# A decoder layer on one core: the context is projected during self attention instead of ahead of it

**Trace summary.** One profiled execution on the slowest core, in us unless ns is written; L12 is line 12 of the kernel. 1 busy time (PEld: TensorE's weight loads), 2 busy tenths in 40 slices (PEclk: granted clock), 3 DMA queues, 4 the chain that ended last, 5 costly groups with the idle time before them and its releaser, 6 DMA issues.

```text
span 618.5 us, 11793 instructions
## 1 busy us (share of the span) xinstructions
PE 548.6 (89%) x4161; PEld 309.3 (50%) x4161; DVE 454.1 (73%) x1290; ACT 371.8 (60%) x682; POOL 126.9 (21%) x296
## 2 busy tenths in 40 slices
PE   4975888886888899999999999997999999999994
PEld 4753656654656455454544445463444444544441
DVE  2978777774776987887888788766567677776754
ACT  3542877785777788988888888874232242243220
POOL 1543123442335413202022020210010000000000
PEclk9977899997999999999999999998999999999998
DMA  8888868885532205153341509400522522413510
GB/s 186 212 187 207 194 131 180 186 183 175 135 71 63 60 20 123 45 103 72 72 103 39 117 19 161 105 1 14 193 87 65 179 68 84 159 51 105 155 35 17
DMA packets 45228, 67.43 MB, mean 109 GB/s; under 512 B 6450, under 2 KB 32218, under 8 KB 42458
## 3 DMA queue, kind: packets, MB, share of 16 engines
q1 hardware_dynamic: 42898, 62.55, 42.1%
q0 software_dynamic: 1280, 3.67, 2.0%
q10 hardware_dynamic: 992, 0.46, 0.3%
HBM read 55.39 MB, written 11.27 MB: 108 GB/s over the span
## 4 chain that ended last, share of the span: by engine, by line
PE 44%; issue 29%; ACT 14%; DVE 7%; DMA 4%; POOL 1%; SPq 0%; DVEq 0%; POOLq 0%; ACTq 0%
PE banks L772 14%; PE banks L753 9%; ACT q_region L1078 9%; PE banks L736 9%; ACT p_region L1067 3%; PE banks L788 3%; ACT o_t L1073 2%; DMA qks_d<-kc_region 2%; PE banks L798 1%; PE banks L756 1%; DMA kc_region<-in_ctx 1%; PE banks L810 1%; PE banks L782 1%; DVE kc_region L1200 1%; DVE row_max L1242 1%
## 5 line engine op out<-in xcount | busy, mean ns | idle before, releaser
L1067 ACT ACTIVATE p_region<-banks 128x512 f32<-128x512 f32 (+1 forms) x384 | 194.8, 566 | 47.6 <-PE banks L756 24.3
L1242 DVE TENSOR_REDUCE row_max<-banks 128x1 f32<-128x512 f32 x256 | 160.6, 682 | 32.9 <-PE banks L736 32.9
L1237 DVE CUSTOM_DVE_ANT_0 banks<-banks,mask_qk 128x256 f32<-128x256 f32 (+1 forms) x256 | 84.7, 386 | 35.4 <-PE banks L736 32.3
L753 PE MATMUL banks<-q_region,kc_region 128*128 128x256 bf16 x512 | 96.8, 272 | 6.1 <-ACT p_region L1067 5.8
L1135 ACT ACTIVATE kc_region<-banks 128x512 f32<-128x512 f32 x64 | 38.2, 597 | 104.2 <-PE banks L965 104.2
L736 PE MATMUL banks<-kc_region,q_region 96*128 96x512 bf16 x256 | 97.5, 381 | 0.9 <-DVE row_max L1242 0.9
L1423 DVE TENSOR_TENSOR kc_region<-kc_region,banks 128x512 f32<-128x512 f32 x64 | 44.0, 687 | 43.8 <-PE banks L968 31.1
L1078 ACT CAST q_region<-banks 32x1024 bf16<-32x1024 f32 x64 | 64.3, 1005 | 16.8 <-PE banks L782 15.6
L753 PEld LDWEIGHTS banks<-q_region,kc_region 128*128 128x128 bf16 x512 | 47.7, 98 | 45.2 <-ACT p_region L1067 17.6
L772 PE MATMUL banks<-p_region,v_cross 128*9 128x256 f32 x1024 | 67.3, 381 | 0.0
L953 PE MATMUL banks<-kc_region,ks_region 128*128 128x512 f32 x128 | 65.2, 593 | 0.0
(11 more groups left out here) (149 smaller groups left out, 768.5 us busy)
## 6 DMA issues: line engine op xcount, KB each, us to landing
kc_region<-wt_d SPq DMA_DIRECT2D x128, 128.0 KB, 3.0
kc_region<-kc_d SPq DMA_DIRECT2D x24, 384.0 KB
q_region<-qks_d SPq DMA_DIRECT2D x72, 64.0 KB
ks_region<-qks_d SPq DMA_DIRECT2D x24, 192.0 KB
q_region<-qc_d SPq DMA_DIRECT2D x72, 64.0 KB
qks_d<-kc_region SPq DMA_DIRECT2D x16, 192.0 KB, 5.5
kc_d<-prep_region SPq DMA_DIRECT2D x8, 384.0 KB, 8.7
kc_region<-in_k_plain SPq DMA_DIRECT2D x3, 896.0 KB
```

The costliest lines, as they stand in the source:

```text
L753: mm = nc.tensor.matmul(bank[:, at:at + qs], k_stack[:, n, h, kt * P:(kt + 1) * P], q_stack[:, n, h, 0:qs], start=True, stop=not k.masked)
L1067: nc.scalar.activation(probs[k.name][:, g % 2, h % G, at:at + size], pass2_bank(x, fill)[:, 0:size], ACT.Exp).then_inc(s.p_ready, 1)
L1237: red = nc.vector.tensor_tensor_reduce(out=scores, in0=scores, in1=mask_qk[:].rearrange("p n k -> p (n k)")[:, 0:keys], scale=-1.0, scalar ...
L1242: red = nc.vector.tensor_reduce(row_max[:, j, h:h + 1], pass1_bank(x, fill)[:, at:at + keys], AX_X, ALU.max, negate=True)
```

**Starting point.**

| what | before |
|---|---|
| median of 3 runs | 622.67 us (618.76 to 627.32) |
| the profiled execution, its span | 620.27 us, 618.5 us |
| PE, DVE, ACT, POOL busy | 89%, 73%, 60%, 21% of the span |
| 8 to 50 us: PE, DVE, ACT busy | 36.00, 31.74, 20.91 of 42 us |
| one batch of self attention (98.2 to 116.4 us): PE, DVE, ACT, POOL busy | 14.84, 13.01, 14.24, 8.00 of 18.20 us |
| granted clock of PE from 8 to 50, 50 to 62, 62 to 80, 80 to 98.2 us | 0.92, 0.64, 0.86, 1.00 |

**Task.**

```python
def self_attn(x, W_qkv, W_out):
    q, k, v = split(x @ W_qkv)
    attn = softmax(q @ k.T / sqrt(8) + alibi)      # per head, causal
    return (attn @ v) @ W_out
def cross_attn(query, ctx, Wq, bq, Wk, bk, Wv, bv, Wo, bo):
    Q, K, V = query @ Wq + bq, ctx @ Wk + bk, ctx @ Wv + bv
    return (softmax(Q @ K.T / sqrt(8)) @ V) @ Wo + bo
def experts(x, classifier_w, bias, gate_up, down):
    w = top6_of(softmax(x @ classifier_w.T) + bias) # weights of 40 experts, 8 of them identity
    return x * w_identity + sum_e w[e] * (silu(x @ Wg[e].T) * (x @ Wu[e].T)) @ Wd[e].T
x = layernorm(x + self_attn(x)); x = layernorm(x + cross_attn(x, ctx)); x = layernorm(x + experts(x))
```

**Change tried.** The preparation stage is for x alone, with two banks each for the turned x, for queries with keys and for values. ACT writes the high part of queries and keys, and DVE takes the rest straight from the bank. All eight batches of x and of their parts have buffers of their own, so that self attention takes the residual from the loaded x and doesn't load it again. During self attention of a batch its context is loaded (two buffers), turned (t = 2), projected to keys (t = 11) and to values (t = 12), all in the shared bank; GpSimd splits the keys in steps 3 and 7 of the next batch. The order of loads and stores follows.

```diff
+            def load_context(b):
+                after(sp, c_turned, b - 1)
+                sp.dma_start(c_in[b % 2], c_rows[b]).then_inc(c_loaded[b % 2], 16)
...
+            load_context(0)
             for dst, src in laters:
                 sp.dma_start(dst, src).then_inc(w_loaded, 16)
             for b in range(B):
                 store_qk(b)
-                if b == 1:
-                    load_self(0, 0)
-                elif b == 3:
-                    load_alibi(1)
-                elif b == 5:
-                    load_self(1, 1)
-            for b in range(2):
-                store_kc(b)
-            load_alibi(2)
-            load_self(2, 2)
...
+                if b < NBUF:
+                    sp.wait_ge(qk_stored, 16 * N_QK_STORES * (b + 1))
+                    load_self(b, b % NBUF)
+                if b + 1 < NBUF:
+                    load_alibi(b + 1)
+            load_context(1)
+            sp.wait_ge(qk_stored, 16 * N_QK_STORES * B)
+
+            for b in range(B):
+                if b and b + 2 < B:
+                    load_self(b + 2, (b + 2) % NBUF)
+                if b < NBUF:
+                    load_plain((B + b) % NBUF)
+                elif b < 2 * NBUF:
+                    load_cross_kv(b - NBUF, (B + b - NBUF) % NBUF)
+                else:
+                    load_cross_q(b - 2 * NBUF, (B + b - 2 * NBUF) % NBUF)
+                if b + 2 < B:
+                    load_context(b + 2)
+                if b:
+                    store_kc(b - 1)
...
+            def split_keys(b, half):
+                part = kc_parts[b % KC_BUFS]
+                if half == 0:
+                    pool.wait_ge(ck_read, b + 1)
+                    after(pool, kc_stored[b % KC_BUFS], 16 * (b // KC_BUFS))
+                    nc.gpsimd.tensor_copy(part[:, 0], kc).then_inc(kc_step, 1)
+                    pool.wait_ge(kc_step, 3 * b + 1)
+                    nc.gpsimd.tensor_tensor(kc_rest, kc, part[:, 0], ALU.subtract).then_inc(kc_step, 1)
+                else:
+                    pool.wait_ge(kc_step, 3 * b + 2)
+                    nc.gpsimd.tensor_copy(part[:, 1], kc_rest).then_inc(kc_step, 1)
+                    pool.wait_ge(kc_step, 3 * b + 3)
+                    nc.gpsimd.tensor_tensor(part[:, 2], kc_rest, part[:, 1], ALU.subtract).then_inc(kc_split, 1)
...
+            def turn_context(b):
+                pe.wait_ge(c_loaded[b % 2], 16 * (b // 2 + 1))
                 for n in range(NCT):
+                    mm = nc.tensor.transpose(misc[:, n * P:(n + 1) * P], c_in[b % 2][:, n], ident[:])
+                mm.then_inc(c_turned, 1)
+            def context_keys(b):
+                nc.tensor.matmul(misc, wck_by_dim[:], c_t, start=True, stop=True).then_inc(ck_full, 1)
+            def context_values(b):
+                for n in range(NCT):
+                    mm = nc.tensor.matmul(misc[:, n * P:(n + 1) * P], c_t[:, n * P:(n + 1) * P], w_v[:],
                                           start=True, stop=True)
                 mm.then_inc(cv_full, 1)
...
+                elif t == 2 and now.kind.masked:
+                    pe.wait_ge(max_put, now.maxima_put(1))
+                    turn_context(now.b)
                 elif t == 3 and fin:
                     pe.wait_ge(s.ot_ready, fin.b * NG + NG)
-                    pe.wait_ge(max_put, now.maxima_put(1))
+                    if now.kind.masked:
+                        pe.wait_ge(ct_ready, now.b + 1)
+                    else:
+                        pe.wait_ge(max_put, now.maxima_put(1))
                     turn_outputs(fin, 0)
...
+                elif t == 11 and now.kind.masked:
+                    pe.wait_ge(max_put, now.maxima_put(3))
+                    context_keys(now.b)
+                elif t == 12 and now.kind.masked:
+                    pe.wait_ge(ck_read, now.b + 1)
+                    context_values(now.b)
                 elif t == 13 and nxt:
-                    pe.wait_ge(max_put, now.maxima_put(3))
+                    if now.kind.masked:
+                        pe.wait_ge(cv_read, now.b + 1)
+                    else:
+                        pe.wait_ge(max_put, now.maxima_put(3))
                     turn_max(nxt, 0)
...
+            def copy_keys(b):
+                act.wait_ge(ck_full, b + 1)
+                after(act, kc_split, b)
+                nc.scalar.activation(kc, misc, ACT.Identity, bias=bk_col[:]).then_inc(ck_read, 1)
...
+            def prepare(b, u):
+                dve.wait_ge(qk_high, b + 1)
+                after(dve, split_done, b - 1)
+                nc.vector.tensor_tensor(rest[u], banks[:, 2 + u, :], qk_parts[b][:, 0], ALU.subtract).then_inc(qk_read, 1)
+                dve.wait_ge(v_full, b + 1)
+                nc.vector.tensor_copy(v_self[:, b, :, :, 0:HD], banks[:, 4 + u, 0:S].rearrange("p (n h d) -> p n h d", n=NQT, h=H))\
+                    .then_inc(v_read, 1)
+                dve.wait_ge(qk_read, b + 1)
+                nc.vector.tensor_copy(qk_parts[b][:, 1], rest[u]).then_inc(rest_ready, 1)
...
+            def copy_context(b):
+                dve.wait_ge(c_turned, b + 1)
+                nc.vector.tensor_copy(c_t, misc).then_inc(ct_ready, 1)
+            def context_values(b):
+                dve.wait_ge(cv_full, b + 1)
+                nc.vector.tensor_tensor(
+                    v_cross[:, b, :, :, 0:HD], misc.rearrange("p (n h d) -> p n h d", n=NCT, h=H),
+                    bv_row[:].rearrange("p (h d) -> p h d", h=H).unsqueeze(1).broadcast_to([P, NCT, H, HD]), ALU.add)\
+                    .then_inc(cv_read, 1)
```

More of the change, by code:

```diff
@@ L59 @@
 N_QK_STORES = 2
-PART_BUFS = 3
+KC_BUFS = 2
 N_STACK = TERMS + PARTS
@@ L184, in decoder_layer @@
         prep, prep_early, prep_kc = Carve(prep_region), Carve(p_region), Carve(kc_region)
-        x_in = [prep_kc(NQT * D).rearrange("p (n d) -> p n d", n=NQT) for _ in range(B)]
-        c_in = [prep_kc(NCT * D).rearrange("p (n d) -> p n d", n=NCT) for _ in range(B)]
+        x_in = [prep(NQT * D).rearrange("p (n d) -> p n d", n=NQT) for _ in range(B)]
+        c_in = [prep(NCT * D).rearrange("p (n d) -> p n d", n=NCT) for _ in range(2)]
+        c_t, kc, kc_rest = prep(SC), prep(SC), prep(SC)
+        kc_parts = [prep(PARTS * SC // 2).bitcast(BF16).rearrange("p (a t) -> p a t", a=PARTS) for _ in range(KC_BUFS)]
         x_t = [prep_early(S) for _ in range(2)]
[L188 to L191, removed]
         w_qkv, w_q, w_k = prep_early(3 * D), prep_early(D), prep_early(D)
-        qk_parts = [prep_kc(PARTS * S).bitcast(BF16).rearrange("p (a t) -> p a t", a=PARTS) for _ in range(PART_BUFS)]
-        kc_parts = [prep(PARTS * SC // 2).bitcast(BF16).rearrange("p (a t) -> p a t", a=PARTS) for _ in range(B)]
+        qk_parts = [prep_kc(PARTS * S).bitcast(BF16).rearrange("p (a t) -> p a t", a=PARTS) for _ in range(B)]
+        rest = [prep_kc(2 * S) for _ in range(2)]
+        assert prep_kc.at <= 2 * kc_region.shape[1] // NBUF
         assert prep_early.at <= 2 * G * (CROSS.width - SELF.width)
@@ L271, in decoder_layer @@
         in_loaded = [sem(f"in_loaded{b}") for b in range(B)]
[L272 to L278, removed]
+        x_turned, xt_ready = sem("x_turned"), sem("xt_ready")
+        qk_full, qk_high, qk_read = sem("qk_full"), sem("qk_high"), sem("qk_read")
+        v_full, v_read = sem("v_full"), sem("v_read")
+        rest_ready, split_done = sem("rest_ready"), sem("split_done")
+        qk_stored = sem("qk_stored")
+        c_loaded = [sem(f"c_loaded{n}") for n in range(2)]
+        c_turned, ct_ready = sem("c_turned"), sem("ct_ready")
+        ck_full, ck_read, cv_full, cv_read = sem("ck_full"), sem("ck_read"), sem("cv_full"), sem("cv_read")
+        kc_step, kc_split = sem("kc_step"), sem("kc_split")
+        kc_stored = [sem(f"kc_stored{n}") for n in range(KC_BUFS)]
         class AttnSems:
@@ L358, in ahead, with projected_batches @@
             return (now, t + LEAD) if t + LEAD < H else (nxt, t + LEAD - H)
-        def pairs_of_batches(body):
+        def projected_batches(body):
             for b in range(B):
-                body(b, b % 2, b // 2)
+                body(b, b % 2)
         def pass1_bank(x, fill):
@@ L473, in load_cross_q, with load_ffn_small @@
                 sp.dma_start(resid[:, n], x1_d.rearrange("(b n p) d -> b p n d", b=B, p=P)[b]).then_inc(s.res_loaded[n], 16)
+            def load_ffn_small():
+                sp.wait_ge(sems["self"].y_added, B)
+                sp.wait_ge(cv_read, B)
+                for n in range(KC_BUFS):
+                    sp.wait_ge(kc_stored[n], 16 * len(range(n, B, KC_BUFS)))
+                sp.dma_start(wc_raw, a["L0_ffn_classifier_weight"]).then_inc(raw_loaded, 16)
+                sp.dma_start(ebias, row("L0_ffn_e_score_correction_bias").broadcast_to([P, ET])).then_inc(raw_loaded, 16)
             sp.dma_start(ident[:], a["ident"]).then_inc(id_loaded, 16)
@@ L498, in _ @@
[L498 to L506, removed]
-                load_cross_q(b, (B + b) % NBUF)
```

(125 more changed lines are left out.)

41 lines of the change are left out of this document (11 added, 30 removed).

**Effect.** The edit cost 2.0% of the run time.

| | before | after |
|---|---|---|
| median (4 runs each) | 624.46 us | 633.84 us |
| lowest and highest | 618.76, 627.32 us | 633.36, 635.44 us |
| ratio, 95% interval | | 1.0196 [1.0149, 1.0244] |
| span of the profiled execution | 618.5 us | 632.3 us |
| first score product of self attention | 55.32 us | 31.91 us |

The kernel got slower by about 2%. The three lower rows split the difference of the spans, 13.8 us: self attention begins 55.32 - 31.91 = 23.4 us earlier and takes 180.8 us instead of 144.0, 36.8 more, so cross attention begins 13.3 us later. Cross attention takes 1.4 us more, what follows it 1.0 less. The spans differ by 4.4 us more than the medians (9.4 us), since the profiled execution of the kernel before took 620.27 us, 4.2 under its median; what the slower executions of that kernel do otherwise no trace here shows.

What follows compares the result with a forecast made beforehand. Bound by DVE's splitting before self attention, up to 55.3 us, then by a PE-ACT chain within it. 27 us gained against 26 spent, about 1 us, takes 622.7 to 621 us; range 609 to 633 us.

Steps and rivals of the forecast that it cites:

- the first two terms: Gain ahead of self attention, 27 us, and context work added to eight batches of self attention, 26 us.
- 27 gained against 26 spent: Whole kernel: earlier first score product against longer batches of self attention, about 1 us gained, from 622.7 to 621 us.
- the strongest way to the slower side: Second batch's context lands late and PE stands still; with the full 4.04 us per batch, 635 us; slower had chance 0.18.
- its likeliest case: Whole kernel: 621 us, no change beyond 2%, chance 0.60.
- The start of self attention: First score product moves from 55 to about 28 us, 27 us gained, once all context work in front is removed.
- The projections: Before self attention, PE's work per batch is 2.6 us; eight take 21 us, begun at about 7, ending near 28.
- Should land about then: Before self attention: the first load of stacks should land near 28 us, when the projections end.
- The growth of a batch: Each self attention batch grows by 2.64 to 4.04 us, taken as 3.3; eight batches 26 us.
- The mechanism: Self attention: PE's context pieces, 2.64 us, pass through the shared bank just behind ACT's maxima and extend the PE-ACT chain.
- the copies: Turned context on DVE and keys on ACT, 0.70 us each, add time where the next score products don't hide them.
- GpSimd had room for four split steps: Self attention: GpSimd can take the four split steps; no cost was counted for them.
- the dropped reload of the residual: Self attention: the residual load that goes away was not on the chain; no gain was counted.

**Why the prediction was wrong.**

The forecast was 621 us, no change beyond 2%, with a range of 609 to 633; the kernel took 633.84 us, outside it by 0.8, and its ratio of 1.0196 [1.0149, 1.0244] is clear of no change.

**The main cause.** Context work put into self attention costs no less than its removal ahead of it gives back (31.0 us against 23.4 in the two traces), and one load, the context of the second batch, came 9.3 us late on top. A steady batch became 3.88 us longer (22.05 us instead of 18.17). Both are shown: with that load issued earlier the kernel took 623.87 us, the same as before (ratio 1.0001); with the context work of PE, ACT and DVE left out of seven batches as well, it took 604.9 us with batches of 18.16 us.

In the two traces, whose spans differ by 13.8 us, the account is: 23.4 us gained ahead of self attention; 31.0 us spent on context work in eight batches; 9.3 us for the late context; 3.2 us behind the late stacks of the second batch, with a lower clock; 5.3 us given back by a wait that only the kernel before had, in its fifth batch; 1.0 us less at the end. The forecast had the first two terms alone, at 27 and 26.

**The step that failed: the sum left out the late context load.** The sum was "27 gained against 26 spent". The context of the second batch lies in the load queue behind eight batches of stores and three loads of stacks. The prediction had this as the strongest way to the slower side, at 635 us together with the full growth of batches (which leaves about 7 us for the wait: 622.7 - 27 + 32.3 is 628), and gave slower by over 2% a chance of 0.18, but its likeliest case had nothing for it. The trace of the kernel before had rows for a price, the first from the chain of waits, the others from SyncE's timeline:

```profile
29.03 10.34 DMA qks_d<-kc_region
...
44.41 3.49 SPq L439 DMA_DIRECT2D q_region<-qks_d  x9
47.94 1.11 SPq L445 DMA_DIRECT2D ks_region<-qks_d  x3
...
50.29 5.03 SPq L416 DMA_DIRECT2D qks_d<-kc_region  x4
```

A round of store, wait and load is 10.3 + 4.6 = 14.9 us by these rows, and ten stores at 1.26 us each are 12.6. Behind the first load of stacks come two such rounds and the ten stores: some 42 us, an estimate, before the context is even issued, while PE reaches it little more than one batch (18 to 22 us) after those stacks have landed. In the kernel after, a round took some 17.5 us (stack loads were issued at 17.2, 34.9 and 52.3 us), the ten stores took 11.5 us of issuing, and the load went out at 68.0 us, where PE wanted it at about 63.

That the kernel with the load moved lands at 623.9 us, close to the forecast of 621, is in part luck: the gain was put too high by 3.6 us and the context work too low by 5, and a wait of the kernel before that the prediction didn't see made up for 5.3.

**The start of self attention** was forecast at 28 us and came at 31.9: 23.4 us gained and not 27. Two terms were wrong and nearly cancelled. The projections were put at 2.6 us a batch, 21 us for eight, ending at 28; only the first two batches took so long (2.7 and 2.8 us), the others 1.5, and PE was through at about 21.4 us. The prices had been read from the first batch of the kernel before, where these pieces also took twice what they took later. The four transposes of a context, 0.87 us at 8.25 us, are an example; the next piece starts 15.37 - 14.93 = 0.44 us behind them in the third batch (timeline of PE, kernel before):

```profile
14.93 0.60 PE L681 MATMUL banks<-ident,kc_region 128*128 128x128 f32 x4
15.37 0.60 PE L692 MATMUL banks<-p_region,wq_by_dim 128*128 128x256 f32 x2
```

The granted clock reads 1.00 in both stretches, so why is open. PE then stood for 10.5 us, until the stacks of batch 0 were there. Their path was one store of 4.5 us (12.65 to 17.19 us), the issue of twelve loads (to 21.3 us) and their landing (31.9 us). "Should land about then" had no term for these; the start hung on this path and not on the projections. The Trainium skill's page "DMA: Bandwidth & Descriptors", in its section "Anatomy of one DMA — SWDGE (gpsimd) path", puts about 2 us of a transfer issued from GpSimd down to setup and completion. These were issued by SyncE, and no run here separates that part.

**The growth of a batch** was taken at 3.3 us, in bounds of 2.64 to 4.04, and measured 3.88; the context work of all eight batches is 31.0 us, against 26 forecast. The mechanism was right: the work goes through the shared bank just behind maxima that ACT puts, where PE was already waiting in a chain with ACT. Two terms of it were off. PE's pieces last longer as links of a chain than in a row: keys 1.14 and values 1.16 us, where the preparation stage had shown 0.86 and 0.91; the turning took 0.67, where the preparation stage shows 0.44 once its pieces run at their later speed (the 0.87 of the forecast was from the slow stretch). Each is 0.23 to 0.28 us longer; the sum is 2.97, not 2.64. This agrees with the page "TensorE: Matmul & The Clock Gate" of the Trainium skill, "Step-by-step: what each phase is for": the next matmul is issued without waiting for a drain, so one that nothing follows shows its drain. No run here separates the drain from other delays of a handover. The other term is the copies: 0.9 us of the two stayed uncovered, shown by narrowing both to 32 of 512 columns, which brought batches from 22.05 to 21.15 us and the kernel from 623.9 to 620.3.

**What held.** GpSimd had room for four split steps (busy 11.4 of 22.05 us, and with its splitting kept but the context work of PE, ACT and DVE left out a batch takes 18.16 us). That the dropped reload of the residual was worth nothing is not shown: no run puts it back alone.

**What to carry to other kernels.**

Work moved into a phase with idle engines is free only if it lies beside that phase's chain. Put on a resource that the chain passes through (here one PSUM bank with a fixed order of users), it cost nearly its full latency, copies included, once for each round: 3.88 us a batch for pieces and copies of 4.37 us. Whether a bank of its own for the context would have taken it off the chain was not tried. Price such a piece from start to the moment its reader starts, not by its throughput in a busy stage, and not by its first executions. And when a transfer moves in a queue that one engine issues in fixed order, add up what stands ahead of it, waits included, and compare with when its reader comes to it.

**What the runs showed that was not expected.**

- One wait changed in the load queue, from step 2 to step 11 of a batch, turned a kernel with less work into one 13.5 us slower (637.39 against 623.87 us), and with that wait gone it took 616.5 us.
- The issuing of ten stores in a row took SyncE 11.54 us, one of them 5.35, where two in a row took 0.92 us. The queue's engine is itself held up, and everything it has yet to issue moves back with it.
- Savings by step came out smaller in the total, since waits at the loads of stacks and the granted clock moved with them. Leaving out the turning of seven batches saves 10 us by the step and gave 7.4; leaving out their projections saves 17 and gave 13.3. In both the first batch took 3.2 to 3.3 us longer for the same work, with the granted clock at 0.50 instead of 1.00 from 50 to 55 us. Leaving out both saves 27 and gave 19.0, with a stand of 6.7 us at score products.
- At a granted clock of 0.50 the four turning transposes after the late load took 1.09 us, and 0.67 in a batch without a wait ahead; so the late load cost a little more than its 9.3 us, and moving it gave 10.0.
